# Graph attention: three exponential buffers in nine groups, the low halves on GpSimd, mask pieces on VectorE

## The chip, the core and the metric

The kernel runs on one core of a Trainium2 chip. The metric is device time in microseconds (us), the median of three runs. The engines are named as in the profile: PE (TensorE), DVE (VectorE), ACT (ScalarE), POOL (GpSimd) and SP (the queue from which nearly all DMAs of this part are issued). PSUM is the matmul's output memory, SBUF the working memory.

## What is computed

`x` has 3327 nodes of 256 features, `adj` is a 0/1 matrix of 3327 x 3327. The block is attention over the graph and then a mixture of experts, each behind a layer norm and added to its input. Cut to what matters here:

```python
# attention, 8 heads, key size 64 (node_matrix is the layer norm of x)
keys, queries, values = (einsum('nj,hjk->hnk', node_matrix, W) for W in (Wks, Wqs, Wvs))
atts = einsum('hqk,hmk->hqm', queries, keys) / 8.0
atts = atts - 1e16 * (1.0 - adj)          # adj with ones on its diagonal
atts = softmax(atts, axis=-1)
x = x + einsum('hqm,hmk,hko->qo', atts, values, Wo)
# mixture of experts: gate, the best 2 of 8 experts per node
h = gelu(xf @ we1[e] + be1[e]); y = h @ we2[e] + be2[e]; out = out + combine[:, e:e+1] * y
x = x + out
```

## The kernel before

Three parts run one after the other: `project` (layer norm, queries, keys, values), `attend` and `mix` (output projection, gate, experts). The change touches `attend` alone, which takes from about 200 us to 2126 us of the profiled execution.

The nodes are padded to 3328, which is 26 tiles of 128. Queries are taken in 13 chunks of 256 (`C`), and each chunk is worked through head by head: one chunk with one head is a **step**, 104 in all. A step needs two things.

*The row maximum, one or two steps ahead.* Queries by all 3328 keys, in 14 blocks of at most 512 columns: one matmul each into the two halves of the PSUM tile `ring` (L669), then on DVE an addition of the mask with a running maximum (L520, followed by a read of the accumulator). `row_max` (L525, L527) makes the negative maximum, `row_turn` on PE (L677) transposes it, `row_copy` on ACT (L611) writes it as extra rows into `Q2`, so that the scores come out of the matmul with their maximum already subtracted. The transposed maximum lands in the same two `ring` halves as the blocks, so PE's next block matmul into them waits for `row_copy`.

*The attention itself,* keys on the partitions, 26 key tiles in eight groups `GROUPS = [4, 3, 3, 3, 3, 3, 3, 4]`. For each tile of a group there are three matmuls into `scores` (L690 to L692; the third adds the turned mask). ACT takes the exponentials of the group twice, in f32 into `prob` (L619) and in f16 into `prob_hl` HI (L621). The low half is the difference of the two, in f16 (LO). DVE makes it for seven groups (L533) and POOL for group 3 (L486). PE then weighs the values with both halves into `outp` (L706, L708). `scores`, `prob` and `prob_hl` have two buffers each. When a step's last group is weighed, ACT copies `outp` out (`copy_out`, L626), DVE takes the reciprocal of the row sums (`invert`, L538), and POOL adds the two halves of the output (L497) and multiplies by the reciprocal (L500) into `att`. After every second step SP stores `att` to DRAM.

The order on each engine is written out by hand. `pair_of_steps` is the body for two steps (`u` = 0, 1). PE walks through group slots `g` = 1 to 8: block maximum matmuls of the slot (`WITH_GROUP`), scores of group `g+1` (counted from 0, running over into the next step), weighing of group `g-1`. So the weighing runs two groups behind the scores. In slot 6 the order is `row_turn`, scores, the block maximum, weighing. The engines are coupled by counting semaphores: `probs_done`, `lo_done`, `pool_lo_done`, `used`, `ring_full`, `ring_free`, `inv_done`, `att_done`.

SP runs one queue in program order. In each step it loads K2 (416 KB) and Q2 (32 KB) for the next step, waits until both mask pieces of the step are made (`piece_done`) and loads the next stage (2 x 416 KB of `adj` in f32). In the first step of a chunk's last pair it also loads Q of the next chunk (2 x 128 KB, `load_q`). At the end of a pair it waits for `att_done` and stores `att`. The mask of the next chunk is made piece by piece from the stage: two pieces of 128x832 per step, f32 to bf16, on ACT (L604) behind groups 1 and 3.

## Time and profile before

| what | value |
|---|---|
| median of 3 runs (lowest, highest) | 2672.98 us (2672.56, 2674.59) |
| profiled execution: time, span | 2676.24 us, 2674.5 us |
| busy share of the span: PE, weight loads, DVE, ACT, POOL | 83%, 67%, 74%, 68%, 19% |
| `attend`: copy-out of the first and of the last step | 230.3 us, 2125.1 us |
| PE, DVE, ACT, POOL busy from 1000 to 1500 us | 464, 429, 405, 70 of 500 us |
| mean granted TensorE clock | 0.937 of full speed |

The span is the time between the first and the last instruction of one profiled execution; that execution took 1.7 us more. The busy shares are means over stages with different limits. A start time less the start time before it, on one engine, says more about what a step is made of than a duration does: matmuls are pipelined, and the duration of one includes the way through the array.

### The profile page before, as it was taken

To read this page: it belongs to the slowest core of one execution; us is meant where nothing else is said; L and a number is where in the kernel's file an instruction comes from. 1 tells how busy PE (TensorE), PEld (TensorE's weight loads), DVE (VectorE), ACT (ScalarE), POOL (GpSimd) and SP (SyncE) were. 2 spreads that over 40 slices of the span, in tenths; PEclk is the share of its full clock that TensorE was granted. 3 is DMA by queue.
4 is the path that set the end of the run, shared out by engine and by line. 5 is a ranking of instruction groups with operands and counts; after the bars stand their busy time and mean duration, and the time that the engine had idled before them with its cause. 6 is when DMAs were issued, how large, how long until landed. Compare 5 with 4: busy or idle time off the path is not lost. (4 is left out here: it accounts for less than half of the span.)

```text
span 2674.5 us, 80186 instructions
## 1 busy us (share of the span) xinstructions
PE 2232.2 (83%) x24605; PEld 1782.5 (67%) x24606; DVE 1986.1 (74%) x4592; ACT 1807.5 (68%) x2762; POOL 512.4 (19%) x614
## 2 busy tenths in 40 slices
PE   4849999899989999899989999999999765278882
PEld 2526777677777777677767777777777644156661
DVE  4538899788988899798878898898888666722333
ACT  2437888788878788787878787787877633134441
POOL 2001111111111111111111111111111174045551
PEclk9979999999999999999999999999999986599996
DMA  4562322233223332233322323223231264011115
GB/s 134 131 203 62 90 65 78 75 83 85 79 75 84 78 84 83 64 83 79 83 73 75 83 79 91 61 78 90 72 79 25 62 218 133 18 48 59 57 58 167
DMA packets 152123, 228.91 MB, mean 86 GB/s; under 512 B 41344, under 2 KB 108672, under 8 KB 151680
## 3 DMA queue, kind: packets, MB, share of 16 engines
q1 hardware_dynamic: 143872, 202.36, 27.9%
q0 software_dynamic: 8064, 24.13, 2.7%
q8 instruction: 110, 1.80, 0.3%
q14 instruction: 77, 0.63, 0.1%
HBM read 140.05 MB, written 28.44 MB: 63 GB/s over the span
## 5 line engine op out<-in xcount | busy, mean ns | idle before, releaser
L619 ACT ACTIVATE prob<-scores 128x768 f32<-128x768 f32 (+1 forms) x832 | 725.5, 872 | 183.2 <-PE scores L692 154.3
L690 PE MATMUL scores<-Q,K 128*128 (+1 forms) x2704 | 748.5, 277 | 14.1 <-issue 4.6
L621 ACT ACTIVATE prob_hl<-scores 128x768 f16<-128x768 f32 (+1 forms) x832 | 727.8, 875 | 46.3 <-PE outp L708 46.1
L533 DVE TENSOR_TENSOR prob_hl<-prob,prob_hl 128x768 f16<-128x768 f32 (+1 forms) x728 | 750.9, 1031 | 9.4 <-ACT prob_hl L621 9.2
L691 PE MATMUL scores<-Q,K 128*128 128x256 f16 x2704 | 746.8, 276 | 0.0
L520 DVE CUSTOM_DVE_ANT_0 ring<-ring,mask 128x512 f32<-128x512 f32 (+1 forms) x784 | 498.7, 671 | 164.7 <-PE ring L669 156.0
L669 PE MATMUL ring<-K,Q 128*128 (+2 forms) x1456 | 494.7, 375 | 145.9 <-DMA Q<-q_dram 46.9
L706 PE MATMUL outp<-V,prob_hl 128*128 (+1 forms) x5408 | 594.0, 223 | 2.5 <-DVE prob_hl L533 2.1
L708 PE MATMUL outp<-V,prob_hl 128*128 (+1 forms) x5408 | 571.4, 195 | 0.0
L706 PEld LDWEIGHTS outp<-V,prob_hl 128*128 128x128 f16 x5408 | 498.1, 98 | 13.9 <-DVE prob_hl L533 3.0
L520 DVE CUSTOM_DVE_ANT_0 ring<-ring,spare 128x512 f32<-128x512 f32 (+1 forms) x672 | 427.4, 671 | 104.2 <-PE ring L669 95.7
L708 PEld LDWEIGHTS outp<-V,prob_hl 128*128 128x128 f16 x5408 | 488.4, 99 | 21.0 <-issue 1.3
L692 PE MATMUL scores<-mask,identb 128*128 128x256 bf16 x1456 | 403.2, 277 | 0.0
L690 PEld LDWEIGHTS scores<-Q,K 128*128 (+1 forms) x2704 | 265.9, 98 | 123.4 <-issue 52.9
L692 PE MATMUL scores<-spare,identb 128*128 128x256 bf16 x1248 | 343.4, 275 | 0.0
L669 PEld LDWEIGHTS ring<-K,Q 128*128 (+1 forms) x1456 | 131.3, 97 | 268.1 <-issue 172.0
L691 PEld LDWEIGHTS scores<-Q,K 128*128 128x128 f16 x2704 | 268.1, 99 | 46.5 <-issue 2.2
L497 POOL TENSOR_TENSOR out_sb<-out_sb 128x128 f32<-128x128 f32 x104 | 57.2, 550 | 1185.5 <-ACT out_sb L626 1185.5
L486 POOL TENSOR_TENSOR prob_hl<-prob,prob_hl 128x768 f16<-128x768 f32 x104 | 171.0, 1645 | 487.3 <-ACT prob_hl L621 487.3
L520 DVE DVE_READ_ACCUMULATOR2_ANT blockmax<- 128x1 f32 x1456 | 205.2, 141 | 0.0
L1209 DVE TENSOR_TENSOR att_hl<-att_in,att_hl 128x512 f16<-128x512 f32 x60 | 41.6, 693 | 189.9 <-ACT att_hl L1298 189.9
L1293 ACT ACTIVATE att_in<-att_tp,be_sb 128x128 f32<-128x128 f32 x240 | 68.4, 367 | 145.3 <-PE att_tp L1392 145.3
(186 smaller groups left out, 2227.0 us busy)
## 6 DMA issues: line engine op xcount, KB each, us to landing
K<-K SPq DMA_DIRECT2D x104, 416.0 KB, 3.9
stage<-in_adj SPq DMA_DIRECT2D x97, 416.0 KB, 3.3
stage<-in_adj_t SPq DMA_DIRECT2D x97, 416.0 KB, 4.0
stage<-in_we POOLq DMA_DIRECT2D x16, 512.0 KB, 5.1
q_dram<-qk SPq DMA_DIRECT2D x52, 128.0 KB, 2.4
K<-qk SPq DMA_DIRECT2D x52, 128.0 KB, 2.4
Q<-q_dram SPq DMA_DIRECT2D x26, 256.0 KB, 5.7
att_dram<-att SPq DMA_DIRECT2D x52, 128.0 KB, 2.2
```

Source lines behind the costliest of these rows:

```text
L486: g.tensor_tensor(prob_hl[:, i, LO, 0:cols], prob[:, i, 0:cols], prob_hl[:, i, HI, 0:cols], ALU.subtract).then_inc(pool_lo_done, 1)
L520: v.tensor_tensor_reduce(r, r, masks[parity][:, 0, bass.ds(tile * N + kb * MAXCOLS, cols)], 1.0, -3e38, ALU.add, ALU.max, blockmax[:, tile ...
L533: v.tensor_tensor(prob_hl[:, g % 2, LO, 0:cols], prob[:, g % 2, 0:cols], prob_hl[:, g % 2, HI, 0:cols], ALU.subtract).then_inc(lo_done, 1)
L619: a.activation(prob[:, g % 2, 0:cols], scores[:, g % 2, 0:cols], ACT.Exp)
L621: a.activation(prob_hl[:, g % 2, HI, 0:cols], scores[:, g % 2, 0:cols], ACT.Exp).then_inc(probs_done, 1)
L669: pe.matmul(ring[:, b % 2, 0:cols], Q[:, parity, h, tile * P:(tile + 1) * P], K[:, h, kb * MAXCOLS:kb * MAXCOLS + cols], start=True, stop= ...
L690: pe.matmul(o, K[:, h, t * P:(t + 1) * P], Q[:, parity, h, :], start=True, stop=False)
L691: pe.matmul(o, K2[:, u, t * P:(t + 1) * P], Q2[:, u, :], start=False, stop=False)
L692: last = pe.matmul(o, identb[:, :], masks[parity][:, 1, t * C:(t + 1) * C], start=False, stop=True)
L706: pe.matmul(outp[:, u, tile, 0:VW], prob_hl[:, g % 2, HI, at], V[:, t, h, :], start=(t == 0 and tile == 0), stop=False, skip_group_check=True)
L708: last = pe.matmul(outp[:, u, tile, 0:DK + 1], prob_hl[:, g % 2, LO, at], V[:, t, h, 0:DK + 1], start=False, stop=(t == TILES - 1), skip_g ...
L1293: ins = a.activation(hid[:, u, m * P:(m + 1) * P], hid_ps[:, u, m * P:(m + 1) * P], ACT.Gelu, bias=be1_sb[:, e, m:m + 1])
```

## The change

- `GROUPS` becomes nine groups `[3, 3, 3, 3, 3, 3, 3, 3, 2]`. `prob` and `prob_hl` get three buffers of three tiles instead of two of four. `scores` keeps two, chosen by `(u + g) % 2` since nine is odd.
- All low halves are made on POOL. DVE makes none.
- The two mask pieces of a step go from ACT to DVE (`mask_piece`, now `tensor_scalar`), ahead of the block maxima of slots 1 and 3.
- PE's scores run one group further ahead: in slot `g` stand the scores of group `g+2` and the weighing of group `g-1`.
- The end of a step is moved: `invert` of step s-1 stands on DVE behind the block maxima of slot 3 of step s, and POOL's add and multiply (`finish`) behind the low half of group 2 of step s. SP's own code is not changed, and it still waits for `att_done` of both steps of a pair.
- ACT takes the exponentials of groups 0 and 1 of the next step before `copy_out`, and `row_copy` stands ahead of group 7 (before: group 6). `WITH_GROUP` spreads the 14 blocks over nine slots. The initial conversion of the mask takes its bias as a constant instead of the tile `lift`.

```diff
-GROUPS = [4, 3, 3, 3, 3, 3, 3, 4]
+GROUPS = [3, 3, 3, 3, 3, 3, 3, 3, 2]
+PROBS = 3
...
-WITH_GROUP = {6: (2, range(0, 1)), 7: (2, range(1, 3)), 8: (2, range(3, 5)), 1: (1, range(5, 7)),
-              2: (1, range(7, 9)), 3: (1, range(9, 11)), 4: (1, range(11, 13)), 5: (1, range(13, 14))}
+WITH_GROUP = {6: (2, range(0, 1)), 7: (2, range(1, 3)), 8: (2, range(3, 5)), 9: (2, range(5, 6)), 1: (1, range(6, 8)),
+              2: (1, range(8, 10)), 3: (1, range(10, 12)), 4: (1, range(12, 13)), 5: (1, range(13, 14))}
-POOL_GROUPS = (3,)
-DVE_GROUPS = tuple(g for g in range(NG) if g not in POOL_GROUPS)
...
-        prob = sb("prob", [P, 2, 4 * C], F32)
-        prob_hl = sb("prob_hl", [P, 2, 2, 4 * C], F16)
+        prob = sb("prob", [P, PROBS, GCOLS], F32)
+        prob_hl = sb("prob_hl", [P, PROBS, 2, GCOLS], F16)
...
             def low_half(s, group):
-                cols, i = GROUPS[group] * C, group % 2
+                cols, i = GROUPS[group] * C, group % PROBS
...
+            def finish(s, u, stores):
+
+                o = out_sb[:, u]
+                g.wait_ge(out_copied, s + 3)
+                if stores is not None:
+                    g.wait_ge(stored, stores)
+                g.tensor_tensor(o[:, :, 0:DK], o[:, :, 0:DK], o[:, :, DK + 1:VW], ALU.add).then_inc(att_sum, 1)
+                g.wait_ge(att_sum, s + 2)
+                g.wait_ge(inv_done, s + 2)
+                g.tensor_tensor(att[:, :, u * DK:(u + 1) * DK], o[:, :, 0:DK],
+                                inv[:, u, :].unsqueeze(2).to_broadcast([P, 2, DK]), ALU.mult).then_inc(att_done, 1)
+
             def pair_of_steps(step, c, pair, parity, nxt, last):
                 for u in range(2):
...
+                    for group in range(NG):
+                        low_half(step + u, group)
+                        if group == 2 and u == 0:
+                            finish(step - 1, 1, None)
+                        elif group == 2:
+                            finish(step, 0, step * 8 + 16)
...
+            def mask_piece(n, k, parity, turned):
+
+                v.wait_ge(stage_in, 32 * (n + 1 - H))
+                v.tensor_scalar(masks[parity][:, turned, bass.ds(k * PIECE, PIECE)], stage[:, turned, :],
+                                MASKED, -MASKED, ALU.mult, ALU.add).then_inc(piece_done, 1)
...
+                        if g in (1, 3) and not last:
+                            mask_piece(s + H, pair * 2 + u, 1 - parity, g // 2)
                         for b in blocks if there else ():
...
                         if g == 5 and more:
                             row_max(s + 1)
-                        if g in DVE_GROUPS:
-                            low_half(s, g)
-                        elif g == NG and more:
-                            low_half(s + 1, 0)
-                    invert(s, u)
+                        if g == 3:
+                            invert(s - 1, 1 - u)
...
-                    for g in range(1, NG):
-                        if g == 6 and more:
+                    for g in range(2, NG):
+                        if g == 7 and more:
                             row_copy(s + 1, 1 - u)
-                        exponents(s, g)
-                        if g in (1, 3) and not last:
-                            mask_piece(s + H, pair * 2 + u, 1 - parity, g // 2)
+                        exponents(s, u, g)
                     if more:
-                        exponents(s + 1, 0)
+                        exponents(s + 1, 1 - u, 0)
+                        exponents(s + 1, 1 - u, 1)
                     copy_out(s, u)
...
-                        scored = the_step(u + (g + 1) // NG)
-                        for i in range(GROUPS[(g + 1) % NG]) if scored else ():
-                            score(scored[0], scored[1], scored[2], scored[3], (g + 1) % NG, i)
+                        scored = the_step(u + (g + 2) // NG)
+                        for i in range(GROUPS[(g + 2) % NG]) if scored else ():
+                            score(scored[0], scored[1], scored[2], scored[3], (g + 2) % NG, i)
```

Four places show how the instructions stand. First POOL, from the start of a step in the loop body, before (L486 is the low half of group 3, L497 and L500 end the step):

```order
L486 TENSOR_TENSOR prob_hl<-prob,prob_hl 128x768
L495 REGISTER_ALU
L496 REGISTER_ALU
L497 TENSOR_TENSOR out_sb<-out_sb 128x2x64
L498 REGISTER_ALU
L500 TENSOR_TENSOR att<-out_sb,inv 128x2x64
L485 ISA
```

and now (L480 is the low half, L489 and L492 are the add and the multiply that end the step before):

```order
L480 TENSOR_TENSOR prob_hl<-prob,prob_hl 128x768
L479 REGISTER_ALU
L480 TENSOR_TENSOR prob_hl<-prob,prob_hl 128x768
L479 REGISTER_ALU
L480 TENSOR_TENSOR prob_hl<-prob,prob_hl 128x768
L486 REGISTER_ALU
L489 TENSOR_TENSOR out_sb<-out_sb 128x2x64
L490 REGISTER_ALU
L492 TENSOR_TENSOR att<-out_sb,inv 128x2x64
L479 REGISTER_ALU
L480 TENSOR_TENSOR prob_hl<-prob,prob_hl 128x768
```

The add and the multiply of one step now stand behind three low halves of the next one, and the low halves of groups 3 to 8 stand behind them.

Second DVE at the end of a step before (L538 is the reciprocal, `invert`; L533 a low half; L520 the block maximum):

```order
L517 REGISTER_ALU
L520 ISA ring,blockmax<-ring,mask 128x512
L520 ISA blockmax 128x1
L532 ISA
L533 TENSOR_TENSOR prob_hl<-prob,prob_hl 128x1024
L537 REGISTER_ALU
L538 RECIPROCAL inv<-out_sb 128x2
L517 REGISTER_ALU
L520 ISA ring,blockmax<-ring,mask 128x512
```

and now in slot 3 (L539 is the mask piece, L523 the block maximum, L534 the reciprocal that belongs to the step before):

```order
L539 ISA
L539 TENSOR_SCALAR mask<-stage 128x832
L520 REGISTER_ALU
L523 ISA ring,blockmax<-ring,spare 128x512
L523 ISA blockmax 128x1
L520 REGISTER_ALU
L523 ISA ring,blockmax<-ring,spare 128x512
L523 ISA blockmax 128x1
L533 REGISTER_ALU
L534 RECIPROCAL inv<-out_sb 128x2
```

The reciprocal for which POOL's multiply waits has moved behind the mask piece and both block maxima of slot 3 of the following step.

Third PE in slot 6, now (L671 is `row_turn`, L684 to L686 the scores of group 8, L663 the block maximum, L700 and L702 the weighing):

```order
L671 MATMUL ring<-ident,neg 128x128 x2
L678 REGISTER_ALU
L684 ISA
L684 MATMUL scores<-Q,K 128x256
L685 MATMUL scores<-Q,K 128x256
L686 MATMUL scores<-mask,identb 128x256
L684 ISA
L684 MATMUL scores<-Q,K 128x256
L685 MATMUL scores<-Q,K 128x256
L686 MATMUL scores<-mask,identb 128x256
L660 REGISTER_ALU
L663 ISA
```

Before, four tiles of scores stood in this place (those of group 7), twelve matmuls; now two tiles, six matmuls. Behind the slot's weighing and two block maxima follow the scores of group 0 of the next step; they are to go into the `scores` buffer of group 7 and wait for its exponentials. On ACT, before, from group 5's exponentials on (L611 is `row_copy`, L619 and L621 the exponentials):

```order
L619 ACTIVATE prob<-scores 128x768
L621 ACTIVATE prob_hl<-scores 128x768
L610 ISA
L611 ACTIVATE Q<-ring 64x128
L610 REGISTER_ALU
L611 ACTIVATE Q<-ring 64x128
L617 REGISTER_ALU
L415 REGISTER_ALU
L619 ACTIVATE prob<-scores 128x768
L621 ACTIVATE prob_hl<-scores 128x768
```

and now from group 6's on (L604 is `row_copy`, L613 and L615 the exponentials):

```order
L611 REGISTER_ALU
L613 ACTIVATE prob<-scores 128x768
L615 ACTIVATE prob_hl<-scores 128x768
L603 ISA
L604 ACTIVATE Q<-ring 64x128
L603 REGISTER_ALU
L604 ACTIVATE Q<-ring 64x128
L611 REGISTER_ALU
L613 ACTIVATE prob<-scores 128x768
L615 ACTIVATE prob_hl<-scores 128x768
```

Behind `row_copy`, which waits for `row_turn` of slot 6, now stand group 7's exponentials instead of group 6's.

## Rows read from the trace of the kernel before

**Rows 1.** ACT's timeline: start us, duration us, engine, line, op, out<-in.

```profile
1005.18 0.39 ACT L626 ACTIVATE out_sb<-outp 128x258 f32<-128x258 f32 x1 [0.61 <-PE outp L708]
...
1022.54 0.39 ACT L626 ACTIVATE out_sb<-outp 128x258 f32<-128x258 f32 x1 [0.64 <-PE outp L708]
...
1040.14 0.39 ACT L626 ACTIVATE out_sb<-outp 128x258 f32<-128x258 f32 x1 [0.61 <-PE outp L708]
```

**Rows 2.** PE's waits, 230 to 2126 us: total us, times, longest us.

```profile
PE ring L669 <- DMA Q<-q_dram: 46.9, 12, 4.8
```

**Rows 3.** PE's timeline in the middle of a step.

```profile
1011.61 0.39 PE L669 MATMUL ring<-K,Q 128*128 x1 [0.15 <-DVE blockmax L520]
1011.84 0.27 PE L690 MATMUL scores<-Q,K 128*128 x1
...
1013.35 0.27 PE L669 MATMUL ring<-K,Q 128*128 x1
...
1014.44 0.22 PE L706 MATMUL outp<-V,prob_hl 128*128 x1
...
1014.98 0.28 PE L677 MATMUL ring<-ident,neg 128*128 128x128 f16 x2
...
1016.43 0.38 PE L669 MATMUL ring<-K,Q 128*128 x1
```

**Rows 4.** DVE's timeline, one block maximum.

```profile
1016.96 0.70 DVE L520 CUSTOM_DVE_ANT_0 ring<-ring,spare 128x512 f32<-128x512 f32 x1 [1.35 <-PE ring L669]
1017.57 0.14 DVE L520 DVE_READ_ACCUMULATOR2_ANT blockmax<- 128x1 f32 x1
```

**Rows 5.** ACT's timeline at the row copies of the same step.

```profile
1015.23 0.44 ACT L611 ACTIVATE Q<-ring 64x128 f16<-64x128 f32 x2 [0.62 <-PE ring L677]
...
1016.40 0.81 ACT L621 ACTIVATE prob_hl<-scores 128x768 f16<-128x768 f32 x1
```

**Rows 6.** POOL's timeline, the end of a step.

```profile
463.77 0.57 POOL L497 TENSOR_TENSOR out_sb<-out_sb 128x128 f32<-128x128 f32 x1 [10.61 <-ACT out_sb L626]
464.43 0.40 POOL L500 TENSOR_TENSOR att<-out_sb,inv 128x128 f32<-128x128 f32 x1
```

**Rows 7.** POOL's timeline, a low half.

```profile
1010.72 1.64 POOL L486 TENSOR_TENSOR prob_hl<-prob,prob_hl 128x768 f16<-128x768 f32 x1 [4.00 <-ACT prob_hl L621]
```

**Rows 8.** DVE's groups: count, busy us, mean ns, idle before.

```profile
L538 DVE RECIPROCAL inv<-out_sb 128x2 f32<-128x2 f32 x104 | 16.3, 157 | 1.4 <-ACT out_sb L626 1.4
...
L277 DVE TENSOR_SCALAR K<-K 128x1024 f32<-128x1024 f32 x1 | 0.7, 694 | 16.8 <-DMA K<-in_w_v 16.8
```

**Rows 9.** DVE's timeline in the part behind attention.

```profile
2163.77 4.70 DVE L1069 TENSOR_TENSOR att_hl<-att_in,att_hl 128x512 f16<-128x512 f32 x1
...
2230.75 1.99 DVE L114 TENSOR_SCALAR moments<-work 128x26 f32<-128x26 f32 x1
```

**Rows 10.** POOL's timeline in the same stretch.

```profile
2164.17 1.91 POOL L997 TENSOR_TENSOR w<-stage,one 128x1024 f32 x1
2166.03 1.89 POOL L998 TENSOR_TENSOR w<-stage,one 128x1024 f32 x1
...
2230.50 2.20 POOL L1000 TENSOR_TENSOR w<-stage,w 128x1024 f16<-128x1024 f32 x1
```

**Rows 11.** SP's DMA issues at the end of a chunk.

```profile
465.07 0.64 SPq L471 DMA_DIRECT2D att_dram<-att  x1
466.03 0.52 SPq L435 DMA_DIRECT2D K<-K  x1
...
470.34 0.39 SPq L424 DMA_DIRECT2D stage<-in_adj_t  x1
470.93 1.39 SPq L428 DMA_DIRECT2D Q<-q_dram  x2
```

**Rows 12.** PE's timeline there, with the idle time ahead in brackets.

```profile
479.78 0.61 PE L669 MATMUL ring<-K,Q 128*128 128x512 f16 x1 [4.81 <-DMA Q<-q_dram]
```

**Rows 13.** PE, PEld, DVE, ACT, POOL busy (count), clock, DMA share, GB/s.

```profile
479.80:487.70 7.90, 7.90 (x68) 5.96 (x69) 5.80 (x13) 3.01 (x4) 0.00 (x0) 0.66 0.01 3
```

More of the change, by code:

```diff
@@ L59 @@
 LOADS = ((0, 5), (5, 10), (10, CHUNKS))
-GROUPS = [4, 3, 3, 3, 3, 3, 3, 4]
+GROUPS = [3, 3, 3, 3, 3, 3, 3, 3, 2]
 FIRST = [sum(GROUPS[:g]) for g in range(len(GROUPS))]
 NG = len(GROUPS)
-assert sum(GROUPS) == TILES and NG % 2 == 0
+GCOLS = max(GROUPS) * C
+PROBS = 3
+assert sum(GROUPS) == TILES and NG % 2 == 1 and NG % PROBS == 0
 MAXCOLS = 512
@@ L410, in over_pairs @@
             chunk(CHUNKS - 1, 0, True)
-        def wait_low_half(eng, s, g):
-            groups, done = (POOL_GROUPS, pool_lo_done) if g in POOL_GROUPS else (DVE_GROUPS, lo_done)
-            eng.wait_ge(done, s * len(groups) + groups.index(g) + 3)
         @block.sync
@@ L489, in pair_of_steps @@
             def pair_of_steps(step, c, pair, parity, nxt, last):
                 for u in range(2):
-                    s = step + u
-                    for group in POOL_GROUPS:
-                        low_half(s, group)
-                    o = out_sb[:, u]
-                    g.wait_ge(out_copied, s + 3)
-                    g.wait_ge(stored, (s - u) * 8 + 16)
-                    g.tensor_tensor(o[:, :, 0:DK], o[:, :, 0:DK], o[:, :, DK + 1:VW], ALU.add).then_inc(att_sum, 1)
-                    g.wait_ge(att_sum, s + 1)
@@ L504, in _ @@
+            g.wait_ge(const_p, 2)
+            g.sem_inc(att_done, 1)
+            g.sem_inc(lo_done, PROBS)
             over_pairs(g, pair_of_steps)
+            finish(CHUNKS * H - 1, 1, None)
         @block.vector
@@ L565, in _ @@
             row_max(0)
-            for g in (6, 7, 8):
+            for g in (6, 7, 8, 9):
                 for b in WITH_GROUP[g][1]:
                     block_max(1, 0, b)
-            low_half(0, 0)
             def pair_of_steps(step, c, pair, parity, nxt, last):
@@ L598, in _ @@
             a.activation(identb[:, :], prob[:, 0, 0:P], ACT.Copy).then_inc(const_a, 1)
-            a.wait_ge(const_p, 2)
-            def mask_piece(n, k, parity, turned):
-                a.wait_ge(stage_in, 32 * (n + 1 - H))
-                a.activation(masks[parity][:, turned, bass.ds(k * PIECE, PIECE)], stage[:, turned, :],
-                             ACT.Identity, bias=lift[:, 0:1], scale=MASKED).then_inc(piece_done, 1)
             def row_copy(n, u):
@@ L612, in row_copy, with exponents @@
                                  ACT.Copy).then_inc(row_done, 1)
-            def exponents(s, g):
+            def exponents(s, u, g):
                 n = s * NG + g
                 cols = GROUPS[g] * C
+                there = scores[:, (u + g) % 2, 0:cols]
                 a.wait_ge(scores_done, n + 2)
-                wait_low_half(a, *((s, g - 2) if g > 1 else (s - 1, g - 2 + NG)))
-                a.activation(prob[:, g % 2, 0:cols], scores[:, g % 2, 0:cols], ACT.Exp)
+                a.wait_ge(lo_done, n + 1)
+                a.activation(prob[:, g % PROBS, 0:cols], there, ACT.Exp)
                 a.wait_ge(used, n + 1)
-                a.activation(prob_hl[:, g % 2, HI, 0:cols], scores[:, g % 2, 0:cols], ACT.Exp).then_inc(probs_done, 1)
+                a.activation(prob_hl[:, g % PROBS, HI, 0:cols], there, ACT.Exp).then_inc(probs_done, 1)
             def copy_out(s, u):
-                a.wait_ge(used, s * NG + NG + 2)
+                a.wait_ge(used, s * NG + NG + PROBS)
                 a.wait_ge(att_done, s + 1)
@@ L632, in _ @@
                     at = slice(2 * i * PIECE, 2 * (i + 1) * PIECE)
-                    a.activation(masks[0][:, turned, at], spare[:, at], ACT.Identity, bias=lift[:, 0:1],
+                    a.activation(masks[0][:, turned, at], spare[:, at], ACT.Copy, bias=-MASKED,
                                  scale=MASKED).then_inc(piece_done, 2)
@@ L640, in _ @@
             row_copy(0, 0)
-            exponents(0, 0)
+            exponents(0, 0, 0)
+            exponents(0, 0, 1)
             def pair_of_steps(step, c, pair, parity, nxt, last):
@@ L688, in score @@
                     pe.wait_ge(k2_in[u], 8 * (s - u) + 16)
-                o = scores[:, g % 2, i * C:(i + 1) * C]
+                o = scores[:, (u + g) % 2, i * C:(i + 1) * C]
                 pe.matmul(o, K[:, h, t * P:(t + 1) * P], Q[:, parity, h, :], start=True, stop=False)
@@ L704, in weigh @@
                     at = slice(i * C + tile * P, i * C + (tile + 1) * P)
[L706 removed]
+                    pe.matmul(outp[:, u, tile, 0:VW], prob_hl[:, g % PROBS, HI, at], V[:, t, h, :],
                               start=(t == 0 and tile == 0), stop=False, skip_group_check=True)
[L708 removed]
+                    last = pe.matmul(outp[:, u, tile, 0:DK + 1], prob_hl[:, g % PROBS, LO, at], V[:, t, h, 0:DK + 1],
                                      start=False, stop=(t == TILES - 1), skip_group_check=True)
@@ L719, in _ @@
             row_turn(0)
-            for g in (6, 7, 8):
+            for g in (6, 7, 8, 9):
                 for b in WITH_GROUP[g][1]:
```

28 lines of the change are left out of this document (7 added, 21 removed).

## The prediction, written before the changed kernel ran

> **What bounds the kernel now.** I read the page, then the waits of PE, then the timeline of each engine through one step in the middle of a chunk, then the end of a chunk. Two steps take 17.36 and 17.60 us from copy-out to copy-out [rows 1], so 17.48 on average; the longer one holds the turn of the loop over pairs. PE's own work in it, start to start [rows 3]: a block maximum matmul of 512 columns 0.23, one of 256 columns half of that, three tiles of scores with the 256-column matmul ahead 1.09, so 0.98 alone, three tiles of weighing 0.54, a row turn 0.13. A step has 12 and 2 of the matmuls (2.98), 26 tiles of scores (8.50), 26 of weighing (4.68) and a turn: 16.3 us. So PE works nearly all the time and waits about 1.1 us per step. Most of that is the second block matmul of a slot waiting for DVE, as the row with 0.15 us of idle shows [rows 3]: DVE has a low half between the block maxima. At the end of each chunk PE also waits for the next Q, 12 times, 46.9 us, 3.9 each [rows 2]. Some 91 steps are without that wait, 12 with it.
>
> **The change, part by part.**
> *PE's work* stays 16.3 us: the same matmuls. *ACT* loses two mask pieces and gains one group, and was not the limit. Neither is priced. *DVE* loses seven low halves and gains two mask pieces. A two-operand block maximum starts the next work 0.61 us after it starts [rows 4], so in a slot with two of them DVE needs 1.2 of some 1.9 us and PE's waits for it go: at most -1.1 us per step. What is late next?
>
> *The late reciprocal.* Take M3, the start of the first block matmul of slot 3, as zero. DVE starts on it 0.53 later (matmul 1016.43, maximum 1016.96) [rows 3, 4], the two maxima take 0.61 each, the reciprocal 0.16 [rows 8]: 1.91. POOL, in order, has been standing at its multiply behind group 2's low half; it starts about 0.09 after what it waits for and takes 0.40 [rows 6]: 2.40. Only then comes group 3's low half, 1.64 [rows 7], and about 0.17 until PE weighs (0.09 for the semaphore and a weight load, an estimate): 4.21. PE itself would be there at 0.46 + 0.98 + 0.54 + 0.23 + 0.98 = 3.19. So PE waits 1.0 us in slot 4 of every step. Behind the multiply on POOL are all low halves of groups 3 to 8, and PE and ACT (three buffers) wait for those. POOL's own load would fit: 8 x 1.64, about 1.2 for the group of two tiles, 1.0 for add and multiply, 15.3 us.
>
> *The late exponentials.* From row turn to the second exponential's end behind the row copies are 2.23 us (1014.98 to 1016.40 + 0.81) [rows 3, 5]. That is now group 7, and the scores of the next step's group 0 want its PSUM buffer: 2.40 with the way to PE. PE's work from the turn up to there shrinks, since slot 6 scores only two tiles: 0.13 + 0.65 + 0.23 + 0.54 + 0.46 = 2.01. PE waits 0.39. Before, four tiles stood there (1.31 instead of 0.65), and nothing waited.
>
> *The two together.* Both waits lie on PE one behind the other, and PE's chain from slot 4's weighing round to the next slot 3 has no slack: 16.3 + 1.0 + 0.4 = 17.7 us. The turn of the loop adds 0.12 as before; the rounding of the rows is worth 0.15 either way. I take 17.75, bounds 17.3 (no turn, rounding in favour) and 18.3 (a mask piece in the way, below). Against 17.48 that is +0.27, times 91: +25 us. What is taken from PE's waits for DVE comes back as waits for POOL and ACT.
>
> *The mask pieces.* 1024 columns f32 took 0.69 on DVE [rows 8], so a piece of 832 about 0.6. What matters is the neighbour: a DVE operation of 26 columns took 1.99 us while POOL's 2.20 us subtraction ran (2230.75 and 2230.50) [rows 9, 10]. So a piece waits for the running low half, up to 1.64, and then holds POOL up by about 0.4. In slot 3 DVE is through with slot 2's maxima at M2 + 1.75 and slot 3's first is ready at M3 + 0.53 = M2 + 2.5, so there is 0.75 us of room, and POOL's group 2 ends near M3. I cost it at 0.05; without that cover it is up to 1.2 us per step, since block maxima, reciprocal and multiply are queued behind it. The block maximum has one operand in PSUM and I cost no collision for it.
> The Trainium skill, "SBUF — State Buffer", section "Who interferes with whom", says that a DVE instruction in a mode with both ports and a GpSimd instruction exclude each other for the whole instruction, whoever issues first. By that rule a piece never waits for more than one low half, and the price stays within 1.64 us. The trace is harsher in one place: a DVE subtraction took 4.70 us, through two POOL operations in a row [rows 9, 10].
>
> *The end of a chunk.* SP issues the next Q behind the store of `att`, K2, Q2 and the stage. Before, the store went out at 465.07, 0.24 after POOL's multiply ended (464.43 + 0.40), and the first Q at 470.93, since it waited for the mask [rows 6, 11]. Now the multiply ends at M3 + 2.40, and five more issues stand between: 0.96 and 0.59 measured, three of about 0.6, 3.3 in all. First Q issue at M3 + 5.9. From issue to PE's start it was 470.93 to 479.78 [rows 11, 12], 8.85 in a case with 4.8 of waiting; with the mean wait of 3.9, 7.95: M3 + 13.9. PE wants it at 4.21 + 0.54 + 1.63 + 0.13 + 0.65 = M3 + 7.2. It waits 6.7 instead of 3.9: +2.8. The wait for group 7 hides in it (-0.4). K2 now goes out right ahead of the stage and Q and shares their transfer: +0.5. The clock after the stall was 0.66 of full speed in 7.9 us, partly at 1.2 GHz [rows 13]; a longer stall is no better, +0.3. Together +3.2 (bounds 0 and 6), times 12: +38 us.
>
> *Start and end* of the attention, and the other two parts, are unchanged to within 2 us.
>
> Sum against the profiled execution's 2676.2: +25 + 38 = 2739. The median shown is 3.3 below that execution, so 2736.
>
> **The rivals.**
> *The chain is looser than I think (faster).* If the reciprocal and group 7 come in time, PE goes at its work, 16.4 us: 91 x -1.08 + 38 = -60, 2613. For it: POOL's load is only 15.3 us, DVE is far from full. Against it: the waits follow from orders on single engines and measured durations.
> *A wash.* The waits won on DVE and those lost on POOL and ACT are equal: a step of 17.4 and Q late by a sixth of what I say, -7 + 6, no change, 2673. For it: one of the two new waits may be shorter by the rounding. Against it: it needs the end of a chunk nearly unchanged, with SP's queue five issues behind a later multiply.
> *Mask pieces are passed over (slower still).* Low halves follow each other on POOL as closely as the two operations of rows 10. If a piece gets no turn at a boundary, it is late by another 1.64, and in slot 3 the block maxima, reciprocal and multiply with it: 1.2 us more per step from then on, +110, 2846. Against it: POOL stops at the multiply, so a piece cannot be passed over for long. That the skill's rule excludes this is said above.
> *POOL itself is the bound.* It decides from 0.2 us of gap between its eleven operations, with 0.8 for the two pieces: 18.3 us per step, 2786.
> *Late K2.* It goes out about M3 + 4 and is wanted near M3 + 8.6. It would show as PE waits for a DMA in slot 7, some 0.5 us in every second step: 2760. It is in the forecast's own range.
>
> **How the numbers follow.** Forecast 0.65, own range 2695 to 2780. Looser chain 0.08, a wash 0.08, pieces passed over 0.10, POOL as bound 0.09. The range 2680 to 2805 takes in the bound by POOL and part of the wash and leaves out the rest. A measurement of this kernel can tell 0.2% (5 us) from no change. Faster by more: the looser chain and part of the wash, 0.12. Same: 0.06. Slower: 0.82.
>
> **What would show it.** PE waits for POOL's low half once per step, about 1 us, always at the weighing of group 3; POOL idle ahead of its multiply, released by DVE's reciprocal; PE's scores wait about 0.4 us for ACT once per step; the waits for DVE's block maxima gone; 12 waits for Q of 6 to 8 us; mask pieces of 0.6 us and some up to 2. The forecast is wrong if copy-outs in the middle of a chunk are less than 17.4 us apart, or if the 12 waits for Q stay at 4 us.

## The result: 8% slower, where 2.3% was predicted

The changed kernel takes 2885.96 us (median of 4 runs, 2883.27 to 2890.23) against 2673.78 (2672.56 to 2675.34) for the kernel before in the same series: ratio 1.0796, 95% interval 1.0781 to 1.081. Predicted were 2736 in a range of 2680 to 2805. The sign was right, the size was not, and the range misses the time by 81 us.

Busy time of each engine in the changed kernel, and two of its groups, from the page (count, busy us, mean ns, idle before):

```profile
PE 2227.7 (77%) x24605; PEld 1757.7 (61%) x24606; DVE 1654.0 (57%) x4057; ACT 1690.4 (59%) x2778; POOL 1832.6 (64%) x1448
...
L480 POOL TENSOR_TENSOR prob_hl<-prob,prob_hl 128x768 f16<-128x768 f32 x936 | 1491.2, 1612 | 376.1 <-ACT prob_hl L615 376.1
...
L663 PE MATMUL ring<-K,Q 128*128 (+2 forms) x1456 | 483.3, 376 | 171.6 <-DMA Q<-q_dram 75.1
```

No engine is full: POOL has gone from 19% to 64% of the span and still sits idle 376 us for ACT, and PE has fallen from 83% to 77%. So the time is in waits. Those of PE, whole execution (line waited for, total us, times, longest us):

```profile
PE outp L700 <- POOL prob_hl L480: 96.6, 107, 0.9
PE ring L671 <- DVE neg L530: 96.4, 104, 1.3
PE ring L663 <- DMA Q<-q_dram: 75.1, 12, 6.9
PE ring L663 <- DVE blockmax L523: 50.1, 158, 0.6
...
PE scores L684 <- ACT prob_hl L615: 1.2, 2, 0.8
```

The first and the third row are two of the forecast's three waits, the third the answer to [rows 2]. The forecast's wait for ACT, 0.4 us in every step, is the last row: it came twice. The second row is new and as large as the first: each of the 104 row turns waits about 0.9 us for `neg`, the negated maximum. And the waits for the block maxima, which were to vanish, are all there.

Between copy-outs lie 19.10 us in most steps in the middle of a chunk, 19.99 in two of eight, 26.8 at a chunk's end, all medians; before it was 17.4 to 17.7 and 22.8 [rows 1]. ACT's timeline has one step of each kind:

```profile
1241.72 0.39 ACT L620 ACTIVATE out_sb<-outp 128x258 f32<-128x258 f32 x1 [0.57 <-PE outp L702]
...
1261.74 0.39 ACT L620 ACTIVATE out_sb<-outp 128x258 f32<-128x258 f32 x1 [0.55 <-PE outp L702]
...
1280.81 0.39 ACT L620 ACTIVATE out_sb<-outp 128x258 f32<-128x258 f32 x1 [0.57 <-PE outp L702]
```

From first to last copy-out it is 2102.5 us, against 1894.8 before: +208, nearly the whole loss. The 12 chunk ends have 43 of it (3.6 each, 26.6 instead of 23.0 on average), the other 91 steps 164, or 1.81 each, where the forecast had 3.2 and 0.27.

The step from 1261.74 on shows where. POOL:

```profile
1263.60 1.64 POOL L480 TENSOR_TENSOR prob_hl<-prob,prob_hl 128x768 f16<-128x768 f32 x1 [0.38 <-ACT prob_hl L615]
1265.20 0.82 POOL L489 TENSOR_TENSOR out_sb<-out_sb 128x128 f32<-128x128 f32 x1
1267.42 0.40 POOL L492 TENSOR_TENSOR att<-out_sb,inv 128x128 f32<-128x128 f32 x1 [1.40 <-DVE inv L534]
1267.78 6.44 POOL L480 TENSOR_TENSOR prob_hl<-prob,prob_hl 128x768 f16<-128x768 f32 x4
...
1280.31 1.64 POOL L480 TENSOR_TENSOR prob_hl<-prob,prob_hl 128x768 f16<-128x768 f32 x1 [0.23 <-ACT prob_hl L615]
```

POOL waits 1.40 us for the reciprocal and then does four low halves without a gap, until 1274.2. DVE in the same stretch (L539 is the mask piece, L528 and L530 the two instructions of `row_max`):

```profile
1265.17 0.59 DVE L539 TENSOR_SCALAR spare<-stage 128x832 f32 x1
...
1267.12 0.16 DVE L534 RECIPROCAL inv<-out_sb 128x2 f32<-128x2 f32 x1
1267.80 0.70 DVE L523 CUSTOM_DVE_ANT_0 ring<-ring,mask 128x512 f32<-128x512 f32 x1 [0.52 <-PE ring L663]
...
1271.04 0.17 DVE L528 TENSOR_REDUCE rowmax<-blockmax 128x2 f32<-128x14 f32 x1
1271.24 1.40 DVE L530 TENSOR_SCALAR neg<-rowmax 128x2 f16<-128x2 f32 x1
...
1280.38 2.02 DVE L539 TENSOR_SCALAR spare<-stage 128x832 f32 x1
```

The negation has two elements per partition and takes 1.40 us; before, it took 0.17. It lies inside POOL's row of low halves and ends where one of them ends. So it is in all 103 cases that began beside a low half: the end is within 0.03 us of the low half's end. The one that began beside none took 0.17. The last row is the mask piece of slot 1 of the next step, 2.02 us instead of 0.59, beside the low half that POOL began at 1280.31. And PE, from the first block matmul of slot 3 on:

```profile
1265.32 0.60 PE L663 MATMUL ring<-K,Q 128*128 x2
...
1269.56 0.23 PE L700 MATMUL outp<-V,prob_hl 128*128 x1 [0.92 <-POOL prob_hl L480]
...
1272.79 0.28 PE L671 MATMUL ring<-ident,neg 128*128 128x128 f16 x2 [0.90 <-DVE neg L530]
...
1275.07 0.39 PE L663 MATMUL ring<-K,Q 128*128 x1 [0.30 <-DVE blockmax L523]
1275.58 0.28 PE L684 MATMUL scores<-Q,K 128*128 x1
```

Three waits one behind the other: for the low half (forecast), for the negation (not forecast), and 2.79 us from the turn to the next step's first scores (forecast 2.40).

### The profile page after: what moved, and what is told of

The parts are those of the page before. It is cut to its first block and busy times, and to the rows that moved or that the text cites. A ratio compares the mean times of both kernels' runs of the same rounds, so it can differ in the third digit from the quotient of the medians.

```text
span 2883.5 us, 80216 instructions
## 1 busy us (share of the span) xinstructions
PE 2227.7 (77%) x24605; PEld 1757.7 (61%) x24606; DVE 1654.0 (57%) x4057; ACT 1690.4 (59%) x2778; POOL 1832.6 (64%) x1448
## 5 line engine op out<-in xcount | busy, mean ns | idle before, releaser
L480 POOL TENSOR_TENSOR prob_hl<-prob,prob_hl 128x768 f16<-128x768 f32 x936 | 1491.2, 1612 | 376.1 <-ACT prob_hl L615 376.1
L613 ACT ACTIVATE prob<-scores 128x768 f32<-128x768 f32 x936 | 738.4, 789 | 355.1 <-PE scores L686 209.1
L615 ACT ACTIVATE prob_hl<-scores 128x768 f16<-128x768 f32 x936 | 738.5, 789 | 74.1 <-PE outp L702 73.6
L684 PE MATMUL scores<-Q,K 128*128 (+1 forms) x2704 | 744.5, 275 | 12.8 <-issue 2.4
L523 DVE CUSTOM_DVE_ANT_0 ring<-ring,mask 128x512 f32<-128x512 f32 (+1 forms) x784 | 506.1, 670 | 430.9 <-PE ring L663 426.8
L700 PE MATMUL outp<-V,prob_hl 128*128 (+1 forms) x5408 | 609.7, 223 | 96.6 <-POOL prob_hl L480 96.6
L523 DVE CUSTOM_DVE_ANT_0 ring<-ring,spare 128x512 f32<-128x512 f32 (+1 forms) x672 | 433.8, 670 | 357.2 <-PE ring L663 353.3
L663 PE MATMUL ring<-K,Q 128*128 (+2 forms) x1456 | 483.3, 376 | 171.6 <-DMA Q<-q_dram 75.1
L700 PEld LDWEIGHTS outp<-V,prob_hl 128*128 128x128 f16 x5408 | 496.9, 98 | 145.5 <-issue 94.3
L702 PE MATMUL outp<-V,prob_hl 128*128 (+1 forms) x5408 | 583.7, 195 | 0.0
L702 PEld LDWEIGHTS outp<-V,prob_hl 128*128 128x128 f16 x5408 | 490.1, 99 | 18.1 <-issue 3.3
L686 PE MATMUL scores<-mask,identb 128*128 128x256 bf16 x1456 | 400.6, 275 | 0.0
L686 PE MATMUL scores<-spare,identb 128*128 128x256 bf16 x1248 | 342.1, 274 | 0.0
L684 PEld LDWEIGHTS scores<-Q,K 128*128 (+1 forms) x2704 | 265.6, 98 | 122.2 <-issue 58.7
L663 PEld LDWEIGHTS ring<-K,Q 128*128 (+1 forms) x1456 | 120.1, 98 | 229.7 <-issue 198.0
L523 DVE DVE_READ_ACCUMULATOR2_ANT blockmax<- 128x1 f32 x1456 | 205.1, 141 | 0.0
L604 ACT ACTIVATE Q<-ring 64x128 f16<-64x128 f32 x208 | 45.5, 266 | 214.4 <-PE ring L671 214.4
L492 POOL TENSOR_TENSOR att<-out_sb,inv 128x128 f32<-128x128 f32 x105 | 41.8, 398 | 194.3 <-DVE inv L534 194.2
L1386 PE MATMUL att_tp<-attT,w 128*128 128x128 f16 x1440 | 130.7, 227 | 39.1 <-ACT attT L1281 38.7
L686 PEld LDWEIGHTS scores<-mask,identb 128*128 128x128 bf16 x1456 | 143.9, 99 | 18.1
```

The lines of the kernel that those rows point to most:

```text
L480: g.tensor_tensor(prob_hl[:, i, LO, 0:cols], prob[:, i, 0:cols], prob_hl[:, i, HI, 0:cols], ALU.subtract).then_inc(lo_done, 1)
L523: v.tensor_tensor_reduce(r, r, masks[parity][:, 0, bass.ds(tile * N + kb * MAXCOLS, cols)], 1.0, -3e38, ALU.add, ALU.max, blockmax[:, tile ...
L613: a.activation(prob[:, g % PROBS, 0:cols], there, ACT.Exp)
L615: a.activation(prob_hl[:, g % PROBS, HI, 0:cols], there, ACT.Exp).then_inc(probs_done, 1)
L663: pe.matmul(ring[:, b % 2, 0:cols], Q[:, parity, h, tile * P:(tile + 1) * P], K[:, h, kb * MAXCOLS:kb * MAXCOLS + cols], start=True, stop= ...
L684: pe.matmul(o, K[:, h, t * P:(t + 1) * P], Q[:, parity, h, :], start=True, stop=False)
```

## The experiments

The theory from the two traces: the loss is made of separate waits on PE's chain, (1) POOL held up by the late reciprocal, (2) the negation on DVE shut out by POOL, (3) the slot-1 mask piece shut out by POOL, (4) Q late at the chunk's end. Rivals: POOL's load as such, one wait that only covers another, and the slot with two tiles of scores. Twelve kernels were run. "After" is the changed kernel, whose time is 2886. Each ratio is to the kernel before in the same series, and "steps of" gives the two usual distances between copy-outs in the middle of a chunk (19.10 and 19.99 in after).

**The negation without the shut-out instruction**

```diff
-                v.tensor_reduce(rowmax[:, :], blockmax[:, :, :], AX, ALU.max).then_inc(rowmax_done, 1)
-                v.wait_ge(rowmax_done, n + 1)
-                v.tensor_scalar(neg[:, :, DK:DK + 1], rowmax[:, :].unsqueeze(2), -1.0, None, ALU.mult).then_inc(neg_done, 1)
+                v.tensor_reduce(neg[:, :, DK], blockmax[:, :, :], AX, ALU.max).then_inc(neg_done, 1)
...
-            a.activation(ident[:, :], prob[:, 0, 0:P], ACT.Copy)
+            a.activation(ident[:, :], prob[:, 0, 0:P], ACT.Copy, scale=-1.0)
```

> The changed kernel, but the DVE tensor_scalar that makes the negative row maximum (2 columns) is gone: the reduction writes the maximum in f16 itself and the row turn multiplies by minus the identity. Theory A (the small tensor_scalar is shut out by POOL's running low half): in the changed kernel it takes 1.4 us instead of 0.17 and the row turn comes 1.06 us late in every step, so 103 x 1.06 to 1.2 = 109 to 124 us go: 2765 to 2780 us, and PE's 96 us of waits for it vanish. Rival B (the chain over the late reciprocal sets the step by itself, and the row turn has slack): under 20 us, 2866 or more. Removing the instruction for its own 0.3 us alone would give 31 us.

Measured: 2789.55 us, ratio 1.0433 (1.0414 to 1.0453), 96 us less than after, which is what PE's row of waits for `neg` had (96.4). Steps of 17.95 and 18.87. The last instruction ahead of the turn, by its tile (duration min/median/max in ns, first and last start). In after:

```profile
L530 DVE TENSOR_SCALAR neg<-rowmax x104: 172/1404/1494, 202.2 to 2310.4; 128x2 f16<-128x2 f32 x104
```

And in this kernel:

```profile
L528 DVE TENSOR_REDUCE neg<-blockmax x104: 174/174/177, 203.1 to 2207.8; 128x2 f16<-128x14 f32 x104
```

The reduction lies inside the same row of POOL's low halves (1214.95 to 1223.00, the reduction at 1218.22) and isn't held up in any of 104 cases, 90 of which lie wholly within a low half. The Trainium skill, "SBUF — State Buffer", section "Who interferes with whom", says of this chip that `tensor_scalar` can enter a mode with both ports and contends with GpSimd then, and that `tensor_reduce` never does. By that rule only the negation is shut out, and both rows agree.

The control, the same edit in the kernel before, where the negation took 0.17 us:

> The kernel before with the negation of the maximum gone in the same way. Control for the first experiment: if its 96 us came from POOL holding the negation up, the kernel before, where it took 0.17 us, gains at most 0.2 us per step, 0 to 20 us: 2655 to 2675 us. Rival (the shorter chain to the row turn is worth the time by itself, whatever POOL does): 50 us or more.

Measured: 2664.91 us against 2673.28, ratio 0.9968 (0.9956 to 0.9979), 8 us. So the shorter chain is worth about 8 (6 to 12 by the interval), and the other 88 are the shut-out.

**The mask pieces back on ACT**

```diff
-                        if g in (1, 3) and not last:
-                            mask_piece(s + H, pair * 2 + u, 1 - parity, g // 2)
...
                         exponents(s, u, g)
+                        if g in (2, 4) and not last:
+                            mask_piece(s + H, pair * 2 + u, 1 - parity, (2, 4).index(g))
```

> The changed kernel, mask pieces back on ACT (behind groups 2 and 4). Theory A (a piece on DVE is shut out by POOL and holds the block maxima behind it): the piece of slot 1 takes 2.0 us in every second step, and the steps behind it are 0.9 us longer: 91 x 0.45 = 41 us go, 2845 us, and mid-chunk steps are 19.1 us all. Rival B (the longer step is the turn of the loop over pairs, which costs before 0.24 us too): at most 10 us, 2876. Rival C (ACT's extra 1.8 us per step delays the exponentials): slower than 2886.

Measured: 2897.92 us, ratio 1.0835 (1.0817 to 1.0853), 12 us more than after. The long steps are gone (19.99 becomes 19.20), 24 of them, -19 us. But the step behind a chunk's end goes from 19.6 to 21.6 and the end itself from 26.8 to 27.3, +30 in all. PE's waits there:

```profile
PE ring L671 <- DVE neg L530: 96.5, 104, 1.3
PE ring L663 <- DMA Q<-q_dram: 77.5, 12, 7.0
PE ring L663 <- DVE blockmax L523: 60.8, 110, 2.6
```

The first block maxima over the next chunk's mask wait for ACT's last piece (2.6 instead of 0.6 at most). The pieces cost little, and where they were put back they cost as much in another place.

**The reciprocal one slot earlier**

```diff
-                        if g == 3:
+                        if g == 2:
                             invert(s - 1, 1 - u)
```

> The changed kernel, the reciprocal on DVE behind the block maxima of slot 2 instead of slot 3, one word. Theory A (POOL's multiply waits for it, and group 3's low half behind it): POOL's 194 us of waits for it go, PE's wait of 1.09 us at the weighing of group 3 goes, 103 x 1.0 = 103 us, 2783 us. Rival B (POOL is full anyway and the wait only moves): 0 to 30 us, 2856 or more. Rival C (the row turn is tied to the end of POOL's low half, so that what is won in slot 4 is partly lost in slot 6): half, 2830.

Measured: 2733.72 us, ratio 1.0217 (1.0199 to 1.0234), 152 us less than after. Steps of 17.60 and 17.96. POOL goes through its end of a step without waiting:

```profile
1188.36 1.64 POOL L480 TENSOR_TENSOR prob_hl<-prob,prob_hl 128x768 f16<-128x768 f32 x1 [0.38 <-ACT prob_hl L615]
1189.96 0.41 POOL L489 TENSOR_TENSOR out_sb<-out_sb 128x128 f32<-128x128 f32 x1
1190.44 0.62 POOL L492 TENSOR_TENSOR att<-out_sb,inv 128x128 f32<-128x128 f32 x1
1191.03 6.44 POOL L480 TENSOR_TENSOR prob_hl<-prob,prob_hl 128x768 f16<-128x768 f32 x4
```

Of PE's 107 waits for a low half, 96.6 us, 3 are left, 2.0 us: this line of the change cost nearly 1.0 us in each step, as the forecast has it. The rest of the 152, more than 50 us, comes mostly from the negation, which now meets a low half that is further on: its median falls to 0.99, and PE's wait for it from 96.4 to 54.9, 41 us.

**All three together**

> The three edits of the runs before together. If the causes add: 115 + 41 + 103 = 259 us, 2627 us, with mid-chunk steps of 17.0 us. If one POOL bound lies behind them (low halves 8 x 1.60 + 1.16, add and multiply 1.0: 15.0 us of a step) it decides nothing, and PE's own 16.3 us are the floor: 2560. If POOL's gaps count (0.2 us at each of 11), 17.2 us per step and 2650.

Measured: 2699.1 us, ratio 1.0085 (1.0064 to 1.0106). The three apart give 96 + 152 - 12 = 236; 41 of these were counted twice, which leaves 195, and 187 was measured. In the middle of a chunk the steps are 17.19 and 17.45, now 0.2 us shorter than before. What is left over the kernel before is the chunk's end: 24.9 us where it has 22.8, and 20.3 behind it (ACT's piece again) where it has 17.8.

**Scalars from memory instead of constants**

```diff
-                                MASKED, -MASKED, ALU.mult, ALU.add).then_inc(piece_done, 1)
+                                factors[:, 0:1], factors[:, 1:2], ALU.mult, ALU.add).then_inc(piece_done, 1)
```

The negation takes its -1 from `factors` as well. The aim was a slower form of the instruction that is not shut out.

> The changed kernel, all of its DVE instructions kept and in their places, but the two kinds of tensor_scalar (mask pieces, negative row maximum) take their factors from an SBUF column instead of a constant, as the layer norm's tensor_scalar does, whose 256 columns take 0.41 us, one column per cycle. Theory A (the fast form of the instruction is shut out by POOL, the slow one is not): the negative takes 0.2 us instead of 1.4 even though POOL's low half runs, mask pieces take 1.0 us always and never 2.0, and PE gets back 1.1 us per step and 0.8 in every second one: 103 x 1.1 + 45 x 0.8 = 149 us, 2737. Rival B (any DVE instruction that reads and writes SBUF is shut out): unchanged or slower, 2886 to 2930. Rival C (the mask piece, now 0.45 us longer, holds up slot 3's maxima and the reciprocal): 0.4 us per step less gained, 2775.

Measured: 2893.94 us, ratio 1.0818 (1.08 to 1.0836). The form isn't slower than the first by more than 0.12 us, and it is shut out the same way:

```profile
L533 DVE TENSOR_SCALAR neg<-rowmax,factors x104: 232/1403/1493, 204.4 to 2320.7; 128x2 f16<-128x2 f32 x104
```

So this edit didn't reach the state that it was to test; whether a slower form escapes stays open. With the reciprocal moved too:

> The run before with the reciprocal behind slot 2's block maxima. If the late reciprocal is worth 1.0 us per step beside the lock too: 2737 - 103 = 2634 us, mid-chunk steps of 17.0. If it was worth more only because the small tensor_scalar then met another phase of POOL's low halves (moving it alone gave 1.5 us per step): 17.2 and 2655. If POOL is the bound by then: 17.5 or more, 2690.

Measured: 2738.62 us, ratio 1.024 (1.022 to 1.026), 5 us over the kernel with the reciprocal alone. It is the base of the next one.

**The next Q at the start of a chunk**

```diff
-                    if isinstance(pair, int) and u == 0 and not last:
-                        load_q(c + 1, 1 - parity)
...
+            def next_q(c, parity):
+                sp.wait_ge(scores_done, c * H * NG + 1)
+                load_q(c + 1, 1 - parity)
```

`next_q` is called once ahead of the loop over a chunk's pairs. In the changed kernel with the two edits above:

> The run before, and SP issues the next chunk's Q at the start of a chunk instead of in its last pair. Theory A (PE's wait for Q, 6.4 us 12 times, and the lower clock behind it set the long step of each chunk): the step of 25.8 us becomes one of 17.2, 12 x 8.5 = 102 us less than the run before. Rival B (part of the long step is something else, a chunk's last pair is code of its own): only 12 x 6.4 = 77. Rival C (the Q loads now collide with K2 at the start of the chunk): under 60.

Measured: 2658.12 us, ratio 0.9935 (0.9917 to 0.9952). The long step of each chunk falls from 25.5 to 17.4 us, and the row of 12 waits for Q (77.5 us) is gone. The same edit in the kernel before:

> The kernel before, with the next chunk's Q issued at the start of a chunk. Theory A: its 12 waits of 3.9 us and 1.1 us each of lower clock go: 12 x 5.0 = 60 us, 2616. Rival B: only the waits themselves, 47 us, 2629. Rival C: K2 comes later and PE waits for that, under 30.

Measured: 2608.37 us, ratio 0.9754 (0.9738 to 0.977). A chunk's end takes 17.25 instead of 22.8 us, and 12 x 5.6 = 67 is all of the 65 us gained.

**What the change is worth with its obstacles gone**

The negation and the reciprocal as above, the early Q, and the slot-1 piece moved behind its slot's block maxima:

```diff
+                        ahead_of_all = g == 3 or (isinstance(pair, int) and u == 1)
-                        if g in (1, 3) and not last:
+                        if g in (1, 3) and ahead_of_all and not last:
                             mask_piece(s + H, pair * 2 + u, 1 - parity, g // 2)
...
+                        if g == 1 and not ahead_of_all and not last:
+                            mask_piece(s + H, pair * 2 + u, 1 - parity, 0)
```

> The changed kernel with four edits: the negation of the maximum gone (the reduction writes into neg, the turning identity is negated), the reciprocal behind the block maxima of slot 2, the mask piece of slot 1 moved behind the block maxima of its slot (in the last step of a chunk it stays ahead of them), and the next Q issued at the start of a chunk. Theory (three DVE operations in POOL's way plus the late Q are all that the changed kernel loses): steps of about 17.2 us, as in the kernel with all three edits, and without its two long steps per chunk; chunk ends like other steps; first to last copy-out about 1820 us, 2600 to 2615 us in all, so level with the kernel before with the early Q (2608). Rival (something else in the new arrangement costs as well, the slot with two tiles of scores above all): steps stay at 17.4 to 17.7, 2620 to 2650 us.

Measured: 2589.17 us, ratio 0.9687 (0.9671 to 0.9704). It beats both kernels, and the kernel before with the early Q by 19 us, with intervals apart. The kernel before with the early Q still has the negation, whose removal was worth 8 us there (the control above), so some 11 us would be left between equals; that is an estimate from the two runs. The steps are 16.9 to 17.0 us, less than expected. The page's busy row:

```profile
PE 2171.5 (84%) x24605; PEld 1759.3 (68%) x24606; DVE 1497.7 (58%) x3953; ACT 1681.4 (65%) x2778; POOL 1819.6 (70%) x1448
```

POOL has the same work as in after and more of the span. So the load on POOL wasn't what held after up. Two steps of each chunk are still long. In the one of 20.6 us stands the early Q: SP's K2 and Q2 are issued behind the store and the Q, and PE's scores wait for them, about 2 us in each of 11 chunks (24.4 us in 17 cases in all). The one of 18.1 us ends before that Q is issued, and PE has no wait for a DMA in it. It holds three of a chunk's four `raise_diagonal`, in which DVE takes the maximum of 128 columns of the next chunk's mask and the diagonal; the change left them as they were. In the kernel before, and in this one:

```profile
L542 DVE TENSOR_TENSOR spare<-spare,diag x24: 216/219/227, 328.9 to 1835.7; 128x128 bf16 x24
...
L545 DVE TENSOR_TENSOR spare<-spare,diag x24: 516/1134/1679, 322.4 to 1753.4; 128x128 bf16 x24
```

So the negation is not the only instruction of DVE's old ones that is held up; this one is too, beside the low halves. PE waits 0.8 us for block maxima and 0.5 for `neg` in that step. That the long step comes from it was read from the trace and not tested; neither step is mended here.

**The slot with two tiles**

`GROUPS = [3, 3, 3, 2, 3, 3, 3, 3, 3]`, so that slot 6 scores three tiles, in the kernel with four edits and in after:

> The kernel with four edits, with GROUPS = [3, 3, 3, 2, 3, 3, 3, 3, 3], so that the group of two tiles is no longer group 8, whose scores stand in slot 6 between the row turn and the second block matmul. Theory (late exponentials, the wait of the prediction): slot 6 has 0.33 us more of PE's work, the wait behind the turn shrinks by as much: -0.3 to -0.4 us per step, 30 to 40 us less than the kernel with four edits. Rival (PE's own work of 16.3 us and the semaphores are the bound by now, and the wait only moves to the slot that is short): within 10 us.

Measured: 2609.28 us, ratio 0.9759 (0.9732 to 0.9786), 20 us slower, not 30 to 40 faster. PE from the turn to the scores of the next step, first with the two-tile slot 6:

```profile
1137.08 0.28 PE L675 MATMUL ring<-ident,neg 128*128 128x128 f16 x2
...
1137.87 0.38 PE L667 MATMUL ring<-K,Q 128*128 x1
...
1138.60 0.38 PE L667 MATMUL ring<-K,Q 128*128 x1
1139.29 0.39 PE L667 MATMUL ring<-K,Q 128*128 x1 [0.31 <-DVE blockmax L526]
1139.84 0.28 PE L688 MATMUL scores<-Q,K 128*128 x1 [0.16 <-issue]
```

and then with three tiles:

```profile
1151.42 0.28 PE L675 MATMUL ring<-ident,neg 128*128 128x128 f16 x2
...
1152.51 0.38 PE L667 MATMUL ring<-K,Q 128*128 x1
1153.25 0.38 PE L667 MATMUL ring<-K,Q 128*128 x1
1153.94 0.39 PE L667 MATMUL ring<-K,Q 128*128 x1 [0.31 <-DVE blockmax L526]
1154.45 0.28 PE L688 MATMUL scores<-Q,K 128*128 x1
```

The three block matmuls come 0.7 us apart in both, since there are two halves of `ring` and each matmul waits for DVE to empty one. The chain begins behind slot 6's scores. More scores there start it 0.3 later (1.09 instead of 0.79 behind the turn), and the next step's scores come at 3.03 instead of 2.76. So the wait is DVE's chain through the two halves, and a longer slot 6 lengthens the way instead of filling it.

> The changed kernel with GROUPS = [3, 3, 3, 2, 3, 3, 3, 3, 3] and nothing else. Theory (the wait behind the row turn comes from slot 6 with two tiles and adds to the others): -0.3 to -0.4 us per step, 2845 to 2855 us. It may come out above that, since another phase of POOL meets the negation and the mask pieces. Rival (the turn is late because of the negation, so a longer slot 6 hides nothing): 2880 to 2890 us.

Measured: 2875.66 us, ratio 1.0758 (1.074 to 1.0776), 10 us less than after: far from the theory, and 4 us below the rival's range. From the turn to the first block matmul it is 1.21 there and 0.88 in after, to the next step's scores 3.15 and 2.82 (medians).

## Why the prediction was wrong, step by step

- *PE's work, 16.3 us.* Right as far as the runs show: the shortest steps are 16.8 to 17.0.
- *DVE's waits go, at most -1.1.* This step failed: 44.8 us of PE's waits for the block maxima before are 50.1 now. Most of them stand in the same place as before, at the third block matmul behind the row turn: 31.3 us before (94 of the 163 waits) and 27.4 now (92 of 158). The working took a row with 0.15 us of idle in the steady part for the typical one and gave DVE's low halves as the cause. Its rows of the turn end at 1016.43 [rows 3]; these follow:

```profile
1017.86 0.39 PE L669 MATMUL ring<-K,Q 128*128 x1 [0.30 <-DVE blockmax L520]
...
1018.37 0.28 PE L690 MATMUL scores<-Q,K 128*128 x1
```

  From the turn to these scores it is 3.39 us, where PE's work with four tiles is 2.67 by the prediction's own numbers. So 0.7 of the 1.1 us that PE lost per step lay here, in the restart of DVE's chain, and stay: 2.79 less 2.01 is 0.8 now.
- *The late reciprocal.* Right. From M3 to the weighing of group 3 it was 4.23 us in the step that starts at 1261.74 (4.21 predicted; that it agrees to the hundredth is luck, its parts are off by up to 0.1). PE waited 0.92 by the trace's idle time and 1.09 from start to start. The experiment with the reciprocal in slot 2 shows the cause.
- *The late exponentials.* The exponentials were right: in that step the second of group 7 ends 2.24 us behind the turn (2.23). The consequence wasn't: the scores come at 2.79, since the third block matmul starts at 2.28 and the scores 0.51 behind it. The term was 0.39 and came to 0.8, and its cause is DVE's chain, as the three-tile slot shows. It was there before as well (the rows above), so "nothing waited" was wrong, and of the forecast's two terms for this place, DVE's waits gone and 0.39 for ACT, neither came. Why the scores start 0.51 and not 0.23 us behind a block matmul there, before and after alike, is open.
- *What was missed: the negation.* The step read, "The block maximum has one operand in PSUM and I cost no collision for it", and priced the collision for the mask pieces alone. This step failed too, and it is the larger part: the question had to be asked of each instruction that DVE already had. The rows for it were there: 26 columns took 1.99 us beside a POOL subtraction [rows 9, 10]. The negation is the same kind of instruction. It took 0.17 us in all 104 cases before, where POOL was idle 81% of the time. It stands right ahead of the row turn, on PE's path, at a moment when POOL has four low halves in a row: +1.06 us in the step above, and 88 us in all, 0.85 per step, by the two experiments. `raise_diagonal` is another one that was not asked about: 0.22 us before, 1.0 at the median after. In the changed kernel its step is longer by 1.8 us, like the others, so no price of its own shows there.
- *The mask pieces, 0.05 with a bound of 1.2.* The piece of slot 3, on which the working spent itself, cost nothing on PE's path (0.59 us, POOL's add 0.82 instead of 0.41, hidden by the wait for the reciprocal). The piece of slot 1 wasn't looked at. It took about 2.0 us in 24 steps, and these two of eight are 0.9 longer, 0.2 per step on average. None was passed over: the longest took 2.04, less than a whole low half and its own 0.59.
- *The end of a chunk.* Right in size: the wait for Q is 75.1 / 12 = 6.3 (6.7), against 3.9 [rows 2]. One of them, at SP:

```profile
496.70 0.64 SPq L465 DMA_DIRECT2D att_dram<-att  x1
497.67 0.52 SPq L429 DMA_DIRECT2D K<-K  x1
498.38 0.50 SPq L426 DMA_DIRECT2D Q<-q_dram  x1
499.15 1.28 SPq L417 DMA_DIRECT2D stage<-in_adj  x1
500.52 0.39 SPq L418 DMA_DIRECT2D stage<-in_adj_t  x1
501.12 1.39 SPq L422 DMA_DIRECT2D Q<-q_dram  x2
```

  Between the multiply's end (496.46) and Q are 4.66 us instead of 3.5 (0.24 and 3.3), mostly as one stage issue takes 1.28; the way from issue to PE's start is 7.39 (508.51) instead of 7.95. PE gets there late itself, for it has waited for the negation, and so the wait is no longer. The end step as a whole is 3.6 longer and not 3.2; the negation's wait is in it too, 1.00 here.
- *The sum.* 17.75 + 1.06 + 0.4 + 0.2 = 19.4 us per step, where 0.4 is what the place behind the turn took beyond the 0.39; 17.5 + 1.8 = 19.3 was measured. The experiments on their own add up to within 8 us (195 and 187).
- *The rivals.* "POOL itself is the bound" (2786) is ruled out: the kernel with four edits has the same work on POOL in 2589 us. "Passed over" (2846) didn't occur. "Late K2" didn't either: PE's waits for a DMA in `attend` are the 12 for Q. "A wash" had the ends nearly unchanged and the middle equal; neither was. The looser chain is nearly what is found once the negation and the reciprocal are out of the way: 16.9 us where it had 16.4. The range was too narrow because the bounds of the collision were taken for the two new instructions and not for the old ones.

## What to carry to other kernels

When work moves to GpSimd, ask of every instruction that VectorE already has in the stretch whether it can be shut out and what stands behind it: its price is what is left of GpSimd's instruction, not its own duration, and two elements per partition cost 88 us here where a reduction in their place wasn't held up. An instruction of an in-order engine that waits in the middle of the chain makes all behind it wait: one slot for the reciprocal, moved alone, brought back 152 us of the 212 lost. Before an arrangement is judged, such one-line obstacles are taken out, since the same change loses 8% with them and, with four small edits, is ahead of the kernel before with the same early load by 19 us, of which 8 are the negation's removal, worth as much there.

## What was not expected of the hardware

- A `tensor_scalar` of two columns waits for the rest of GpSimd's subtraction as one of 832 columns does: 1.40 us at the median, 1.49 at most, beside 1.64 of the subtraction, and 0.17 alone. Taking the scalar from memory changes nothing in that (1.40 at the median).
- What isn't held up beside the same subtractions: `tensor_reduce` of 14 x 2 columns (0.174 at the median, 0.177 at most), the block maximum with one operand in PSUM (0.70 within a low half and outside one). The reciprocal of two columns isn't either, but in the changed kernel POOL stands waiting for it; it is seen in the kernel with four edits, where 34 of 105 lie wholly within a low half and take 0.166 at most.
- The matmul chain through two PSUM halves that VectorE must empty ran at 0.74 to 0.77 and 0.65 to 0.69 us per link behind the row turn in all 14 kernels (medians), with low halves on DVE or on POOL and with 0.80 to 1.47 us ahead of it. What differed was when it began.
